# Rebuilding the first stage of a scan, router and mixture-of-experts kernel: logits from the residual sum, normalisation on ScalarE, one weight scale per expert

### What is the reference?

```python
ah = tanh(a)
y[t] = ah * y[t-1] + b * x[t]                      # a scan along each sequence
x = layernorm(x + y @ w_out.T + b_out)             # without gain or bias
logits = x @ router_w.T
top_w, top_i = top_k(softmax(logits), 2);  top_w /= sum(top_w)
h = gelu(x @ w1[e], exact);  out = sum over the two e of top_w * (h @ w2[e])
x = layernorm(x + out)
```

### Which lines change?

- The router weights are centred (each expert's mean over D is subtracted) and multiplied with the scan output, with x and with the bias as eight more columns of the projection and of the residual sum. The logits are then these columns times the reciprocal deviation. The second transposes and their copies go away.
- The scan reads the transposed chunk directly from its bank; b is folded into the projection weights. ScalarE copies the transposed chunk for the logits.
- ScalarE normalises (scale and shift); VectorE makes the shift.
- SyncE issues the stores and most weight loads, several of them interleaved with the chunks.
- Parameters have semaphores of their own, so that the first chunks start before all are there.
- Top 2 works on the logits; the two weights come from one exponential of their difference. The mask `both` is kept token tile by expert.
- Each expert has its own scale for w1 and w2, found through a TensorE sum over partitions. Expert 0's are found in the first stage; its first split (w1) comes during routing, its second waits for the first gather. The scales of a tile's expert are read by its number, and VectorE multiplies the gathered token weights by one of them (`weigh`).

```diff
@@ tensor engine
 def project(c, r, quarter):
 ...
+                        pe.matmul(two[1 + u][:, k, 0:DE], y[u][:, dc, k * P:(k + 1) * P],
+                                  woT[:, dc, :], start=(dc == 0), stop=False)
+                pe.wait_ge(xTc_done, c + 1)
                 for k in range(CT):
                     for dc in range(DC):
+                        last = pe.matmul(two[1 + u][:, k, D:DE], xT[u][:, dc * CH + k * P:dc * CH + (k + 1) * P],
+                                         rwT[:, dc, :], start=False, stop=(dc == DC - 1))
+                last.then_inc(proj_done, 1)
-            def transpose_xs(c, u, quarter):
-                ...
-            def logits(c, r, quarter):
-                ...
+            def add_norms(lo, hi):
+                pe.wait_ge(sq_done, 2 * hi)
+                pe.matmul(norms[:, lo:hi, :], ones32[:, :], sq[:, lo:hi, :], start=True, stop=True
+                          ).then_inc(norm2_done, 1)
-            skewed(pe, NCH, [(0, transpose_x), (2, project), (4, transpose_xs), (5, logits)], unroll=RING)
+            skewed(pe, NCH, [(0, lambda c, u, quarter: transpose_x(c, u, quarter) if c >= 2 else None), (1, project),
+                             (None, first_norm)], first=NCH, unroll=RING)
 ...
+            add_norms(1, E)
             pe.wait_ge(tables_ready, 1)
             skewed(pe, NJ, [(1, up), (2, down)], last=LAST, there=tiles_used(pe))
@@ scalar engine
-            def scale_b(c, r, quarter):
+            def copy_xT(c, r, quarter):
                 u = r % 2
+                act.wait_ge(scan_done, c + 1)
                 if later(c):
+                    act.wait_ge(proj_done, c - 1)
+                act.activation(xT[u], bank[u][:, :], ACT.Copy).then_inc(xTc_done, 1)
+            def normalise(c, r, quarter):
+                if later(c, RING):
+                    act.wait_ge(xs_stored[r], 16 * quarter)
+                    act.wait_ge(lo_done, c - 3)
+                act.wait_ge(shift_done, c + 1)
+                for k in range(CT):
+                    act.activation(lg[:, c * CT + k, :], res[r][:, k, D:DE], ACT.Copy, scale=rstd[r][:, k:k + 1]
+                                   ).then_inc(lg_done, 1)
+                for k in range(CT):
+                    last = act.activation(xs[r][:, k, :], res[r][:, k, 0:D], ACT.Identity,
+                                          bias=shift[r][:, k:k + 1], scale=rstd[r][:, k:k + 1])
+                last.then_inc(norm_done, 1)
-            skewed(act, NCH, [(3, deviation), (0, scale_b), (4, high_part), (4, copy_xsT), (5, store_x),
-                              (5, square_w1)], unroll=RING)
+            skewed(act, NCH, [(0, lambda c, r, quarter: copy_xT(c, r, quarter) if c >= 2 else None), (2, normalise),
+                              (2, high_part), (1, deviation), (None, square_early), (None, first_size)],
+                   first=NCH, unroll=RING)
 ...
             split_high(0)
+            for e in range(3, E):
+                if e == 5:
+                    act.wait_ge(ex_in, 1)
+                    act.activation(sm[:, :], sm[:, :], ACT.Exp, scale=1.0 / XS).then_inc(ex_out, 1)
+                for m in range(2):
+                    square(m, e)
+            size(1, E, 2)
+            act.wait_ge(scales_ready, 2)
             def gelu(j, u, half):
+                e = act.value_load(expert[0:1, bass.ds(j, 1)], min_val=0, max_val=E - 1)
 ...
             def copy_y(j, u, half):
                 act.wait_ge(down_done, j + 1)
-                act.wait_ge(wsl_loaded[u], 32 * (half + 1))
+                act.wait_ge(wuy_ready, j + 1)
@@ vector engine
-                        out=y[u][:, dc, :], data0=decay[:, dc, :], data1=bx[u][:, dc, :],
+                        out=y[u][:, dc, :], data0=th[:, dc:dc + 1].to_broadcast([P, CH]),
+                        data1=bank[u][:, dc * CH:(dc + 1) * CH],
 ...
+                dve.tensor_tensor(res[r][:, :, :], two[1 + u][:, :, 0:DE], xpb[r][:, :, :], ALU.add
+                                  ).then_inc(add_done, 1)
 ...
-            def normalise(c, r, quarter):
-                ...
-                for k in range(CT):
-                    last = dve.tensor_scalar(xs[r][:, k, :], res[u][:, k, :], mv[u][:, k, 0:1],
-                                             rstd[u][:, k:k + 1], ALU.subtract, ALU.mult)
+                dve.scalar_tensor_tensor(out=shift[r][:, :], in0=mv[u][:, :, 0], scalar=-1.0, in1=rstd[r][:, :],
+                                         op0=ALU.mult, op1=ALU.mult).then_inc(shift_done, 1)
 ...
-            link(dve.tensor_reduce(mx[:, :], lg, AX.X, ALU.max))
-            dve.tensor_tensor(ex[:, :, :], lg, over_e(mx), ALU.subtract).then_inc(ex_in, 1)
-            dve.wait_ge(ex_out, 1)
-            link(dve.tensor_reduce(sm[:, :], ex[:, :, :], AX.X, ALU.add))
-            link(dve.reciprocal(rs[:, :], sm[:, :]))
-            link(dve.tensor_tensor(pr[:, :, :], ex[:, :, :], over_e(rs), ALU.mult))
-            link(dve.tensor_reduce(p1[:, :], pr[:, :, :], AX.X, ALU.max))
+            link(dve.tensor_reduce(p1[:, :], lg[:, :, :], AX.X, ALU.max))
 ...
-            dve.tensor_tensor(te(both), oh1[:, :, :], oh2[:, :, :], ALU.add).then_inc(both_ready, 1)
+            dve.tensor_tensor(both[:, :, :], oh1[:, :, :], oh2[:, :, :], ALU.add).then_inc(both_ready, 1)
+            dve.tensor_tensor(sm[:, :], p2[:, :], p1[:, :], ALU.subtract).then_inc(ex_in, 1)
 ...
+            split_low(0, 0)
             dve.wait_ge(onehot_used, 1)
 ...
+            dve.wait_ge(xg_loaded[0], 16 * SUB)
+            split_low(0, 1)
             dve.wait_ge(wabT_done, 1)
             dve.tensor_copy(wabT[:, :], bank[2][0:K * NT, 0:P]).then_inc(wabT_ready, 1)
-            split_low(0)
+            scales(1, E, 2)
 ...
+            def weigh(j, u, half):
+                e = dve.value_load(expert[0:1, bass.ds(j, 1)], min_val=0, max_val=E - 1)
+                dve.wait_ge(wsl_loaded[u], 32 * (half + 1))
+                if later(j):
+                    apart(dve, ys_ready, SUB * (j - 1))
+                dve.tensor_scalar(wuy[u][:, :], wsl[u][:, :], uny[:, bass.ds(e, 1)], None, ALU.mult
+                                  ).then_inc(wuy_ready, 1)
 ...
-            skewed(dve, NJ, [(1, split), (None, lambda s: split_low(s + 1))], first=E - 1,
+            skewed(dve, NJ, [(2, weigh), (1, split), (None, split_next)], first=NJ - LAST,
                    last=LAST, there=tiles_used(dve))
@@ sync engine
+            def store_x(c, u, quarter):
+                sp.wait_ge(norm_done, c + 1)
+                sp.dma_start(xs_c[c], xs[u]).then_inc(xs_stored[u], 16)
+                sp.wait_ge(hi_done, c + 1)
+                sp.wait_ge(lo_done, c + 1)
+                sp.dma_start(xh_c[c], xhl[u]).then_inc(xh_stored[u], 16)
 ...
+            skewed(sp, NCH, [(0, lambda c, u, quarter: load_x(c, u, quarter) if c >= 2 else None), (None, load_early),
+                             (6, store_x)], first=NCH, unroll=RING)
```

### What did one profiled run look like?

The page is one execution under the profiler, slowest core; times in us unless marked ns, Lnnn a source line. Parts: engine busy times, 40 slices in busy tenths (PEclk is TensorE's granted clock), DMA queues, the critical chain, the costliest instruction groups (busy, mean ns, idle before and its releaser), DMA issues.

```text
span 579.9 us, 12792 instructions
## 1 busy us (share of the span) xinstructions
PE 466.6 (80%) x3913; PEld 409.8 (71%) x3914; DVE 338.1 (58%) x617; ACT 247.8 (43%) x387; POOL 341.1 (59%) x279
## 2 busy tenths in 40 slices
PE   3887787051399989999999999999999999999200
PEld 2676567041288878888888888888888888888100
DVE  2899996898189985534535445354353453543082
ACT  2365466945086763324334243332332433423154
POOL 6244545115718888776766767677677676764332
PEclk9988977555599999999999999999999999999655
DMA  4876959900322354534534446344354454541578
GB/s 135 300 234 206 316 171 373 350 1 2 91 55 38 59 88 69 91 67 73 81 72 74 71 74 89 66 76 76 72 81 73 73 81 72 78 70 20 93 229 297
DMA packets 88794, 67.28 MB, mean 116 GB/s; under 512 B 45688, under 2 KB 84416, under 8 KB 88768
## 3 DMA queue, kind: packets, MB, share of 16 engines
q1 hardware_dynamic: 62544, 38.84, 24.0%
q0 software_dynamic: 16128, 18.93, 21.8%
q10 hardware_dynamic: 10096, 9.19, 4.7%
HBM read 35.17 MB, written 22.32 MB: 99 GB/s over the span
## 4 chain that ended last, share of the span: by engine, by line
PE 58%; DVE 20%; DMA 6%; POOL 5%; issue 5%; ACT 2%; ACTq 1%; SPq 1%; DVEq 0%; POOLq 0%
PE bank L602 10%; PE bank L603 9%; PE bank L604 9%; PE bank L620 9%; PE bank L621 9%; PE bank L622 9%; DVE wbuf L812 5%; DVE arena L773 3%; POOL arena L468 3%; DVE stats L789 2%; POOL xs_rows L491 2%; DMA arena<-arena 2%; DVE fstats L993 2%; DMA arena<-xh_rows,idx 1%; DMA xs_rows<-arena,idx 1%
## 5 line engine op out<-in xcount | busy, mean ns | idle before, releaser
L602 PE MATMUL bank<-arena,wbuf 128*128 128x256 f16 x576 | 158.3, 275 | 24.5 <-DMA arena<-arena 23.4
L980 DVE TENSOR_SCALAR arena<-arena,hs 128x512 f16<-128x512 f32 x144 | 70.6, 490 | 173.2 <-ACT arena L728 170.1
L491 POOL DMA_INDIRECT xs_rows<-arena,idx x72 | 120.2, 1669 | 80.8 <-ACT arena L737 62.5
L603 PE MATMUL bank<-arena,wbuf 128*128 128x256 f16 x576 | 158.2, 275 | 0.0
L604 PE MATMUL bank<-arena,wbuf 128*128 128x256 f16 x576 | 158.2, 275 | 0.0
L620 PE MATMUL bank<-wbuf,arena 128*128 x576 | 157.0, 273 | 1.0 <-ACT arena L737 1.0
L621 PE MATMUL bank<-wbuf,arena 128*128 x576 | 157.0, 273 | 0.0
L622 PE MATMUL bank<-wbuf,arena 128*128 x576 | 157.0, 273 | 0.0
L728 ACT ACTIVATE arena<-bank,unz 128x512 f32<-128x512 f32 x144 | 98.8, 688 | 94.9 <-PE bank L604 94.1
L982 DVE SCALAR_TENSOR_TENSOR arena<-arena,hs 128x512 f16<-128x512 f32 x144 | 108.3, 752 | 5.1
L468 POOL DMA_INDIRECT arena<-xh_rows,idx x72 | 80.5, 1119 | 35.1 <-issue 33.3
(11 more groups left out here) (144 smaller groups left out, 426.0 us busy)
## 6 DMA issues: line engine op xcount, KB each, us to landing
wbuf<-L_ffn_w SPq DMA_DIRECT2D x16, 1024.0 KB, 6.1
xs_rows<-wbuf ACTq DMA_DIRECT2D x17, 256.0 KB, 5.7
wbuf<-L_attn_x SPq DMA_DIRECT2D x16, 256.0 KB, 3.7
xh_rows<-wbuf ACTq DMA_DIRECT2D x16, 256.0 KB, 6.4
wbuf<-xs_rows SPq DMA_DIRECT2D x8, 512.0 KB, 4.6
out<-wbuf SPq DMA_DIRECT2D x8, 512.0 KB, 3.2
arena<-xh_rows,idx POOLq DMA_INDIRECT x72, 2.8
arena<-arena SPq DMA_TRANSPOSE x72, 3.3
```

The costliest lines, as they stand in the source:

```text
L491: nc.gpsimd.indirect_dma_start(out=xs_rows, out_offset=bass.IndirectOffsetOnAxis(ap=idx[:, 2, j * SUB + q:j * SUB + q + 1], axis=0), in_=y ...
L602: pe.matmul(o, w_hi, x_hi, start=(dc == 0), stop=False)
L603: pe.matmul(o, w_hi, x_lo, start=False, stop=False)
L980: dve.tensor_scalar(hi, g[:, q, :], hs[:, 0:1], None, ALU.mult).then_inc(hh_done, 1)
```

### How long did it take before?

| | before |
|---|---|
| median of 3 runs | 581.69 us (581.66 to 582.3) |
| the profiled execution: its time / its span | 581.67 / 579.9 us |
| busy: TensorE, VectorE, GpSimd, ScalarE | 466.6, 338.1, 341.1, 247.8 us |
| chain that ended last, by engine | TensorE 58%, VectorE 20%, DMA 6%, GpSimd 5%, ScalarE 2% |

### What did the forecast say?

VectorE was taken to bound the first stage, TensorE the experts' stretch from 230 to 520 us. Loop and start-up 19 us, routing 4 and first gather 8 summed to 31 us gained: 551 us predicted, range 542 to 565 us.

### Did it help?

Faster: a run takes 2.9% less time than it did.

| | before | after |
|---|---|---|
| median | 581.67 us (579.93 to 582.3, 4 runs) | 564.24 us (563.18 to 567.52, 4 runs) |
| ratio after / before | | 0.971, 95% interval 0.969 to 0.974 |
| the profiled execution: its time / its span | 581.67 / 579.9 us | 564.5 / 562.8 us |
| busy: TensorE, VectorE, GpSimd, ScalarE | 466.6, 338.1, 341.1, 247.8 us | 456.0, 325.6, 329.2, 259.8 us |
| chain that ended last: TensorE, VectorE, DMA, ScalarE | 58%, 20%, 6%, 2% | 63%, 10%, 8%, 5% |

The account below looks back on a forecast made before the run.

Parts of the forecast that it names:

- VectorE bounds the first stage, and the normalisation costs it 2.4 to 2.5 us of each chunk's 5.1: First stage: VectorE sets the 5.1 us between chunks; taking the two normalising instructions, 2.4 to 2.5 us, off it helps.
- too little other work, 2.8 us a chunk: First stage: VectorE's work left per chunk without the normalisation, about 2.8 us, with a small shift coming in.
- 4.2 us a chunk, 15 us over the 16 chunks: First stage's loop: chunks 4.2 us apart, held by transfers and hand-overs between engines, about 0.9 us less each, 15 us together.
- the forecast's 3.6 of 4.2 us: First stage's loop: ScalarE's work estimated to go from 3.1 to 3.6 us a chunk, within 4.2 us a chunk.
- A shorter start-up, 4 us: Start of the kernel: it no longer gathers all parameters first, for which 4 us were allowed.
- Routing without softmax, 4 us: Routing behind the loop: softmax leaves the path and the mask is contiguous, counted as 4 us.
- A first gather of about 1 us brings the first expert matmul 8 us nearer: Between routing and experts: first gather falls from 9.6 to about 1 us, bringing the first expert matmul 8 us nearer.
- Nothing gained or lost in the experts' stretch: Experts, 230 to 520 us: TensorE busy throughout, its matmuls unchanged, so no gain or loss unless new waits reach it.
- strongest case for a slower kernel: Experts: per-tile product waits for gathered weights, holding up splits; 1.1 us on 36 tiles, 40 us, about 590 us; slower 0.05.

### Why was the prediction right in its range, and which of its terms were not?

The main cause of the gain is that VectorE, which bounds the first stage, is no longer held by GpSimd when it normalises a chunk of tokens: 12.6 of the 17.1 us of span come from that stage's loop over 16 chunks. In the kernel before, the two normalising instructions of a chunk ran beside two additions of GpSimd (1.16 and 1.31 us) and mostly took 2.2 to 2.5 us, against 0.72 us while GpSimd was idle. With those additions cut to one column in the kernel before, everything else in place but the bias of the first residual, the 32 normalising instructions (two for each chunk) fell from 32.0 to 11.6 us and routing began 12.7 us earlier, about as much as with the whole change. That the two figures lie so near is partly chance: with its last weight loads issued behind the stores, the rebuilt loop gave about 18 us, so its other parts are worth an estimated 5 to 6 us, which those loads took back.

The Trainium skill, "SBUF — State Buffer", section "Who interferes with whom", says that VectorE and GpSimd share a pair of ports as an exclusive lock: when VectorE's instruction uses both of its pairs, which tensor_scalar can, the second engine to come is blocked for the whole instruction of the first. The trace agrees: a normalising pair that came 0.22 us behind GpSimd's first addition stretched from 0.72 to 2.36 us and ended 0.15 us behind GpSimd's second addition.

- *VectorE bounds the first stage, and the normalisation costs it 2.4 to 2.5 us of each chunk's 5.1.* The bound was right, the reading of the cost was not: the pair took 2.0 us a chunk on average, and 1.3 us of that ((32.0 - 11.6) / 16) was a wait. So the gain did not need the move to ScalarE. With the normalisation put back on VectorE in the rebuilt stage, where 11 of its 16 pairs took 0.73 or 0.74 us, the kernel took 563.5 us (560.5 to 568.7), which can't be told from the changed kernel's 564.2 (563.2 to 567.5). What counts is that the pair no longer runs into GpSimd's additions, on ScalarE or, for the most part, on VectorE in the rebuilt loop. Which of the loop's pieces keeps them apart was not isolated, and the move to ScalarE alone, in the old loop, was not tried. Normalising ahead of the residual sum in the kernel before did not do it (581.8 us; the 32 instructions cost 28.1 us). The forecast also left VectorE too little other work, 2.8 us a chunk: it was busy for 14.0 of 15 us while the chunks came 3.5 us apart, which is an estimated 3.3 us a chunk.
- *4.2 us a chunk, 15 us over the 16 chunks.* Right in kind and a little too much: 4.4 us a chunk and 12.6 us. The chunks were 3.5 us apart before ScalarE began to square weights and 4.0 us with the squares, where ScalarE was full (21.8 of 22 us, with the DMA engines at a share of 0.99) and not at the forecast's 3.6 of 4.2 us. Then the weight loads got in the way: ScalarE waited 7.3 us for a store that SyncE had issued behind five loads of 1 MB and that took 13.1 us to land. With those loads behind the stores routing began 6.1 us earlier and the kernel took 559.0 us. The transfers did bound the end of the stage, as forecast, but through the order in which they were issued and not through their bytes.
- *A shorter start-up, 4 us.* This term failed; it was an allowance that no row of the trace stood behind. The first residual sum came at 19.20 us for 18.93. The chunks' transposes and scans did start earlier, but the first projection waits for the bias (its load landed at 9.0 us) and then for the small matmuls that join router weights and projection, and began at 13.8 us for 15.1. Its eight matmuls took 3.86 us, about as in the kernel before (3.78), and the logits' eight columns, another 1.5 us on the chain, now stand ahead of the sum.
- *Routing without softmax, 4 us.* 2.7 us. One top-2 step ran into GpSimd's last addition (1.30 us for 0.42), and the ranking matmuls gave 0.5 us back: from the mask to the first step behind it was 1.16 us for 0.70.
- *A first gather of about 1 us brings the first expert matmul 8 us nearer.* The gather did fall from 9.59 to 1.21 us, but 3.6 us were gained. This step fell short by 4.4 us, as the start-up did by 4.3: the change put the copy of the token weights behind the weight split that waits for the gather, and SyncE stores those weights ahead of the first transposes. With the copy put first the matmul came 12.7 us behind VectorE's read of the one-hot results, the end of routing, against 17.6 in the changed kernel and 21.2 before: 8.5 us, the forecast size.
- *Nothing gained or lost in the experts' stretch.* Right: 385.4 us before, 386.0 after, with TensorE busy for all of 290 us in the middle. The forecast's strongest case for a slower kernel was that the new product on VectorE, once for each of the 36 tiles, would wait for gathered weights and hold up the tiles. It does wait (67 us in all), but TensorE doesn't wait for VectorE there, so this costs nothing.

So the sum was 31 us and 17 us were measured. The 564.2 us lie 0.8 us inside the upper end of the range, 565 us: the width of the range made the forecast right, and its single figure, 551 us, missed by 13 us. With both faults mended, the loads behind the stores and the copy ahead of the split, the kernel took 551.1 us: the loop then gave 17.9 us, routing 2.7, the hand-over to the experts 8.4 against the kernel before, and the start-up 0.5. That this meets the forecast's 551 us is partly luck, as the loop gave most of what the start-up lacked.

### What carries over to other kernels?

An instruction that takes three times what the same instruction took elsewhere in the trace may well be waiting, although it counts as busy: look for the other engine's instruction that ends with it before its time is entered in a sum as work, and before it is moved to another engine. When transfers share one issuing engine, check what each waits behind: a store that frees a buffer belongs ahead of loads that nobody needs yet, and a transfer on the path ahead of a store that waits for a side result. A gain at one step is only worth what the next wait lets through, so follow the chain from the shortened step to the next engine that works for the result.

### What did the runs show of the hardware?

- Two additions of GpSimd in a row held a pair of VectorE's instructions until 0.15 us behind the end of the second (2.36 us for 0.72). Even a product of 128x2 elements with both inputs in SBUF, 0.16 us alone, took up to 0.97 us beside them, while the residual sum, which reads one input from PSUM, kept its 0.70 us.
- It goes the other way as well: GpSimd's first gather, begun while VectorE ran four weight splits (9.12 us in a row), took 9.59 us and ended 1.2 us behind the last of them. Without them it took 1.21 us.
- SyncE was held for 5.8 us by issuing five loads of 1 MB, one of them for 2.64 us, and a 256 KB store issued next took 13.1 us to land, where the shortest in the same execution took 2.1.
